# Half of a gather's block loads on ScalarE's DMA queue, with addresses read without range checks

## The diff under test

SyncE reads two of a group's four block addresses and loads two blocks. ScalarE reads the other two and loads their blocks, for the group three ahead, right after the first activation of the present one; the first three groups are fetched ahead of the loop. Both engines read two registers, without the check on the engine that the addresses lie in range. The semaphore that counts the loads of a slot, `m_ld`, gets the same sum as before.

```diff
+        def pair(eng, row, n, top):
+            _, at = nc.values_load_multi_w_load_instructions(
+                row[0:1, bass.ds(n * 2, 2)], engines=[eng], min_val=0, max_val=top,
+                skip_runtime_bounds_check_because="worked out on the chip from counts that are bounded by the shapes")
+            return at
...
 # SyncE, fetch(k, h)
-                            _, at = nc.values_load_multi_w_load_instructions(blk_s[0:1, bass.ds(n * G, G)], engines=[mybir.EngineType.SP], min_val=0, max_val=NP - P)
-                            for j in range(G):
+                            at = pair(mybir.EngineType.SP, blk_s, n * 2, NP - P)
+                            for j in range(2):
                                 sp.dma_start(pb[:, h, j, :], p_tab[bass.ds(at[j], P), :]).then_inc(m_ld[h], 16)
...
 # ScalarE
+                        def fetch(k, h):
+                            n = k * U + h
+                            if not there(k, h):
+                                return
+                            at = pair(mybir.EngineType.Activation, blk_s, n * 2 + 1, NP - P)
+                            if there(k, h, U):
+                                act.wait_ge(m_z1, g0 + n - U + 1)
+                            for j in range(2):
+                                act.dma_start(pb[:, h, 2 + j, :], p_tab[bass.ds(at[j], P), :]).then_inc(m_ld[h], 16)
+
                         def step(k, h):
                             one(k, h)
+                            fetch(*moved(k, h, 3))
                             if there(k, h, 1):
                                 two(*moved(k, h, -1))
                             if there(k, h, 3):
                                 save_sum(*moved(k, h, -3))
+                        for h in range(3):
+                            fetch(0, h)
                         turns(act, step)
```

## The computation

```python
h = h @ emb_w + emb_b
for i in range(4):
    ef = jnp.concatenate([h[row], h[col], edge_attr], axis=1)
    ef = jax.nn.silu(ef @ edge_w1[i] + edge_b1[i])
    ef = jax.nn.silu(ef @ edge_w2[i] + edge_b2[i])
    ef = ef * edge_mask
    agg = jax.ops.segment_sum(ef, row, num_segments=n)
    nf = jnp.concatenate([h, agg], axis=1)
    nf = jax.nn.silu(nf @ node_w1[i] + node_b1[i])
    nf = nf @ node_w2[i] + node_b2[i]
    h = (h + nf) * node_mask
out = (h @ out_w + out_b) * node_mask
```

## Where the time went without the edit

| what | value |
|---|---|
| time, median of 3 runs | 12415.84 us (12411.02 to 12424.66) |
| the profiled execution's own time | 12461.87 us |
| its span | 12460.1 us |
| mean granted TensorE clock | 0.714 of full speed |
| busy: PE, DVE, ACT, POOL | 63%, 47%, 22%, 47% of the span |
| groups of L1's edge stage | 832, from 2930 us to 9290 us, with the node networks between the rounds |

### Profiler output for the unedited kernel

One profiled execution on the slowest core, in us unless ns is written; L12 is line 12 of the kernel. 1 busy time (PEld: TensorE's weight loads), 2 busy tenths in 40 slices (PEclk: granted clock), 3 DMA queues, 4 the chain that ended last, 5 costly groups with the idle time before them and its releaser, 6 DMA issues. The chain is left out here.

```text
span 12460.1 us, 234687 instructions
## 1 busy us (share of the span) xinstructions
PE 7880.7 (63%) x51180; PEld 6347.3 (51%) x51181; DVE 5857.6 (47%) x15110; ACT 2710.7 (22%) x7708; POOL 5895.4 (47%) x7980
## 2 busy tenths in 40 slices
PE   1211244446777767877678776777766444568899
PEld 1111133334666646666466664666653333468798
DVE  5222454443444535545345453445442111149999
ACT  1111132331111111111111111111111333202254
POOL 3666443333555535555355554555542666302254
PEclk7555555556888878888788887888875555569999
DMA  1000122223444434444344443444442000003222
GB/s 46 3 3 3 42 75 62 78 73 87 129 127 128 130 94 132 134 128 131 93 127 132 129 131 100 124 127 128 128 112 66 6 6 6 3 22 82 64 72 63
DMA packets 1109641, 1036.46 MB, mean 83 GB/s; under 512 B 222011, under 2 KB 892512, under 8 KB 1108646
## 3 DMA queue, kind: packets, MB, share of 16 engines
q1 hardware_dynamic: 826082, 576.11, 17.0%
q0 software_dynamic: 162176, 235.53, 8.8%
q10 hardware_dynamic: 121280, 223.63, 4.9%
HBM read 774.38 MB, written 260.14 MB: 83 GB/s over the span
## 5 line engine op out<-in xcount | busy, mean ns | idle before, releaser
L1324 POOL DMA_INDIRECT qg<-q_tab,qidx x3328 | 3174.2, 954 | 3141.4 <-DVE qidx L1440 1991.4
L1360 PE MATMUL ps<-eat,we 4*128 4x512 f32 x1664 | 1086.5, 737 | 1252.2 <-DVE oht L1449 753.3
L929 PE MATMUL ps<-rhs_i,ohi 128*128 128x128 f32 (+2 forms) x8640 | 1212.1, 266 | 686.4 <-issue 674.7
L895 POOL COPY near<-x 128x48 bf16 x2160 | 645.2, 336 | 1708.8 <-PE ps L920 721.2
L1362 PEld LDWEIGHTS ps<-oht,pb 128*128 128x128 f32 x6656 | 1059.3, 242 | 763.7 <-issue 763.7
L929 PEld LDWEIGHTS ps<-rhs_i,ohi 128*128 128x128 f32 (+1 forms) x8640 | 999.4, 162 | 818.7 <-issue 771.5
L1449 DVE TENSOR_SCALAR oht<-places,iota_p 128x512 f32<-128x512 bf16 x832 | 425.1, 511 | 2092.5 <-DMA pb<-p_tab 1918.9
L1481 DVE SCALAR_TENSOR_TENSOR macc<-macc,keep_s,ps 128x128 f32<-128x128 f32 x3328 | 1147.2, 345 | 531.5 <-remote 148.2
L1414 ACT ACTIVATE h<-z2b 128x512 f32<-128x512 f32 x832 | 524.2, 630 | 3424.8 <-DVE z2b L1467 1671.3
L1074 PE MATMUL ps<-rhs_m,ohi_m 128*128 x2880 | 713.1, 402 | 864.0 <-issue 478.5
L1362 PE MATMUL ps<-oht,pb 128*128 128x128 f32 x6656 | 1256.2, 347 | 1.8 <-issue 1.8
(11 more groups left out here) (369 smaller groups left out, 8858.5 us busy)
## 6 DMA issues: line engine op xcount, KB each, us to landing
pb<-p_tab SPq DMA_DIRECT2D x3328, 64.0 KB
agg_by_src<-macc ACTq DMA_DIRECT2D x832, 256.0 KB
places<-place_by_src SPq DMA_DIRECT2D x832, 128.0 KB
places_i<-place_by_meeting SPq DMA_DIRECT2D x360, 256.0 KB, 3.2
places_i<-place_by_meeting SPq DMA_DIRECT2D x720, 128.0 KB, 2.9
qg<-q_tab,qidx POOLq DMA_INDIRECT x3328
y_tab<-yb SPq DMA_DIRECT2D x25, 765.0 KB, 3.5
eat<-rows_by_src SPq DMA_DIRECT2D x832, 8.0 KB
```

What stands on the lines that cost most here:

```text
L929: m = pe.matmul(ps[:, bass.ds(to[j], width)], ohi[:, h, j, :], rhs[:, h, j, 0:width], start=False, stop=True, skip_group_check=True)
L1324: pool.indirect_dma_start(qg[:, h, j, :], None, q_tab, IndirectOffsetOnAxis(ap=qidx[:, h, j:j + 1], axis=0)).then_inc(m_got[h], 16)
L1360: pe.matmul(z1[:, :], we, eat[:, h, :], start=True, stop=False)
```

## Timing with the edit

New time over old: 1.0142, so slower.

The kernel became slower: 12610.67 us in the median (12602.44 to 12621.1), against 12424.36 us (12411.02 to 12471.61) for the kernel before in the same series, ratio 1.0142 with a 95% interval of 1.0128 to 1.0157. The profiled execution has a span of 12609.3 us, 149 us more than before.

The account below looks back on a forecast made before the run. Loads of P's rows bound L1's edge stage, SyncE's instructions setting about 7.0 us per group. GpSimd's 5.1 plus some 0.5 gives 5.6: 1.4 us less times 832 groups, 1165 us, so 11250 us, range 10880 to 11800.

Parts of the forecast that it names:

- VectorE waits for the blocks: L1's edge stage: VectorE's build of oht waited for the load of pb, 75.2 of 200 us, 2.6 us per group.
- SyncE's stretch of 3.8 us: SyncE's load of four registers with their checks, per group; counted as its own instructions, most of it to go.
- the next limits: Edge stage once SyncE leaves the path: GpSimd 5.1 us, TensorE 4.4 us; 5.6 us per group expected with the allowance.
- GpSimd's 5.1 us: Four gathers per group at 957 ns each, plus 36.6 us of "issue" gaps over 114 gathers.
- TensorE's 4.4 us: TensorE's step in the edge stage at the full clock, said to be longer at the half clock.
- hand-overs and slow-clock steps: Allowance of some 0.5 us per group in the edge stage, included in the expected 5.6 us.
- ScalarE's added work: Register load and two issues, about 1.1 us, landing in the z1-h1-h2 chain: 13330 us; chance of slower 0.03.

## Looking back

### Why the prediction was wrong

**The cause.** The change took VectorE's wait for P's blocks away, and GpSimd, whose indices VectorE copies, came to run the gathers of two groups without a pause (9.7 us). TensorE's semaphore counts of that time reached VectorE only about 1.7 us after the last gather ended. Then VectorE's bias on the second product, its sums and its index copy had to run one after the other before the next gathers could start, a pause of 5.05 us. Two groups so took 14.7 us, 7.35 us each. Before the change a group took 7.16 us: with the wait for the blocks in place most biases stood beside the gathers (79% started while gathers ran, 52% after the change), and the pause was 2.18 us.

With one more wait on GpSimd, and all the rest of the change in place, the next indices were copied before the gathers ahead of them ended (in all 597 pauses between 3000 and 8900 us; in the kernel after in 1 of 369). The pause fell to 2.64 us, and the kernel took 12132.66 us instead of 12610.67 us. Gathers of two groups without a pause were still there, and at 6.24 us per group they were cheaper than those of one group (7.33 us). So the loss lay in the late counts together with the chain of VectorE behind them, and not in the pairs as such.

**That VectorE waits for the blocks, and that the change removes this wait: right.** That idle time fell from 2092.5 us in the run to 40.6 us. The stage did not get shorter by it: the idle time before the bias grew from 380.2 to 2782.1 us.

**That SyncE's stretch of 3.8 us was its own instructions: wrong in size.** In the trace of before the load of the registers takes 468 ns in the median, each of some five register operations 147 ns and each of four checks 18 ns:

```profile
L1345 SPq FUSED_REGOPS  x4112: 2/147/1088, 2930.9 to 9276.0; - x196
L1345 SPq SEQ_ASSERT  x3328: 1/18/1399, 2931.2 to 9276.6; - x196
L1345 SPq TENSOR_LOAD <-blk_s x832: 2/468/1040, 2930.3 to 9274.7; - x167
```

(ns min/median/max.) Together 0.47 + 5 x 0.147 + 4 x 0.018 = 1.3 us, not 3.8. The maxima above 1 us are the hint. The timeline of before shows what ran beside the stretch from 5044.12 to 5047.91:

```profile
5042.28 0.94 POOL L1324 DMA_INDIRECT qg<-q_tab,qidx  x1 [1.64 <-issue]
...
5044.12 0.30 SPq L1344 DMA_DIRECT2D eat<-rows_by_src  x1
...
5046.20 0.94 POOL L1324 DMA_INDIRECT qg<-q_tab,qidx  x1 [0.30 <-issue]
5047.91 1.45 SPq L1347 DMA_DIRECT2D pb<-p_tab  x4
5049.24 0.94 POOL L1324 DMA_INDIRECT qg<-q_tab,qidx  x1 [2.09 <-DVE qidx L1440]
```

SyncE crept along while GpSimd gathered, until 5047.14, and issued the blocks 0.8 us later. Over the stage of the kernel before, 14% of SyncE's queue instructions that started over 1 us into a row of gathers (gathers without a pause between them) took over 500 ns, and 0.4% of those that started over 2 us after one. Reading these lines beside GpSimd's would have told that SyncE's queue is slower while GpSimd gathers.

**That the next limits run side by side: this step failed.** The forecast put GpSimd's 5.1 us and TensorE's 4.4 us per group beside each other and allowed 0.5 us for hand-overs and slow-clock steps, 5.6 us in all. Measured were 7.35 us: half of 9.7 us of gathers and half of a pause of 5.05 us, so some 2.5 us per group where the forecast had 0.5 us. The hand-overs from TensorE largely wait for the gathers to end, so a cycle is the gathers plus the chain behind them, in sum. Where GpSimd gathered nothing and SyncE loaded whole blocks with as many bytes instead, a group took 5.0 us and the kernel 10706.29 us (one run, at a granted clock of 0.97 instead of 0.76 in the same 200 us), and the idle time before the bias was 9.9 us in the run instead of 2782.1. That run has neither the gathers' 5.1 us nor the late counts, so it shows the stage without this coupling and does not test the 5.6 us.

**That ScalarE's added work was the risk: wrong mechanism.** The forecast named the way to a slower kernel as ScalarE's load and issues in the chain of activations, at 13330 us. With the checks alone taken away and nothing put on ScalarE the kernel took 12605.66 us; with all six loads on ScalarE 12601.65 us; with two loads moved and the checks kept 12646.32 us. All show two groups' gathers in a row, and the time does not follow ScalarE's load.

**What was not the cause.** The granted clock fell from 0.80 to 0.76 over the stage (2950 to 9250 us) and TensorE's busy time rose from 7880.7 to 8342.1 us in the run. But in all 341 rows of gathers over 9 us of the kernel after (3000 to 8900 us) the product that the next bias reads was over by its record before the gathers ended, by 3.63 us in the median, so there a slower TensorE was hidden behind the gathers. In one such cycle the late count came at 5047.59, and no work of TensorE lies between it and the next gather: bias at 5047.61, sums to 5049.98, index copy at 5050.26, gather at 5051.21.

**What stays open.** Whether GpSimd's issuing of the gathers or the transfers that they start hold the counts back was not separated: taking the gathers from GpSimd removed both. The profile models the ends of TensorE's products, so a count that was held back is not told apart from a product that was finished late. Why the added wait leaves half of the pairs standing stays open too.

### What to carry to other kernels

A wait on one engine can pace another: before removing it, ask what the freed engine will release earlier, and which work ran beside that of other engines because of the wait. Where a slow instruction has a small median and a large maximum, look at what ran beside it before counting it as its own cost. When an unexplained wait ("remote") ends a constant time after another engine's burst, test that burst, and look at what still has to run between the wait's end and the next burst: here one added wait, with which the next indices were copied in time, turned 1.4% slower into 2.5% faster.

### What the runs showed of the hardware

Semaphore counts from TensorE came late while GpSimd ran indirect gathers: 5.25 us after the recorded end of the product in one cycle of the kernel after, and, over 341 rows of gathers (a row: gathers without a pause; these took over 9 us), the first count of the second product came 1.68 us after the row's end in the median. It is no full bar: of the 540 recorded counts of the first product in the kernel after, 30% came while a row ran. And of 328 first products that ended by their record 3 to 6 us into a row of over 9 us, 87% were followed by ScalarE's activation within 0.3 us, so these counts came in time.

SyncE's queue slows in the same rows: in the kernel after, 34% of its instructions that started over 1 us into a row took over 500 ns, against 7% of those over 2 us behind one. ScalarE's queue was not slowed so: under 1% in the same rows, and with all loads of the stage on it 10% in the rows and 11% over 2 us behind one.

The gather's own end is not the end of its transfer: its last landing came 1.35 us after the end of a long row in the median. The Trainium skill, page "Perfetto Trace Analysis", section "DMA Instruction — SWDGE (GPSIMD)", says that the profiler's end of such an instruction is when its descriptors are written, not when the data has moved; the trace agrees, with this 1.35 us. The last landing (1.35 us) and the late counts (1.68 us) lie close together behind the row, but over 318 of the long rows the end of the gathers' last packet (1.23 us in the median) and the late count do not move together (correlation 0.05), so the trace does not show the transfers as the holder.
